# A layer's root product made one stage earlier and handed on through memory

### What does this kernel compute?

```python
h = jnp.maximum(_layernorm(x, axis=-1), 0.0)
x = x + alpha * (segment_mean(h[src] * edge_weight) @ W.T + b)      # layer 1, "weigh"
h = jnp.maximum(_layernorm(x, axis=-1), 0.0)
# layer 2, "norm" makes the inner _sage_conv and both products of the outer one
f = segment_mean(h[src]) @ W1l + h @ W1r + b1                        # 128 -> 256
f = relu((f - bn_mean) * rsqrt(bn_var + BN_EPS) * bn_gamma + bn_beta)
x = x + segment_mean(f[src]) @ W2l + f @ W2r + b2                    # 256 -> 128
```

### What does the change do?

Weigh transposes h itself (8 laps back), multiplies it by both halves of W1r (9 laps back) and ACT copies each half out of the one bank `pf`; SP stores 128x1024 a block to a new table `hw`. To free PSUM, weigh's two banks `paT` become one bank `pT` that both transposes share. Norm loads `hw` in place of `h2` blocks (the gathers still read `h2`), PE makes the neighbours' product alone, DVE adds it to the loaded half in place, and ACT reads that half from SBUF. Norm has one lap more, and its `fT` has four slots where it had two; its x load is issued two laps later.

```diff
--- before.py
+++ after.py
@@ -1402,6 +1402,13 @@
             laps(te, body, DEPTH, 8)
 
 
+def hidden(table, g):
+
+
+    first = g.n * -2 * P + (NG - 1) * 2 * P
+    return table[bass.ds(first, 2 * P), :].rearrange("(k p) j -> p k j", p=P)
+
+
 def weigh_layer(nc, a, c, s):
 
 
@@ -1417,16 +1424,21 @@
         rs = ph.sb("rs", [P, 2, 4 * Q])
         nb = ph.sb("nb", [P, 2, 4 * Q])
         ve, half, root = (ph.sb(n, [P, 4 * Q]) for n in ("ve", "half", "root"))
-        paT = [ph.ps(f"paT{k}") for k in range(2)]
+        hT = ph.sb("hT", [P, 2, Q * P])
+        hw = ph.sb("hw", [P, 4, 2, Q * P])
+        pT = ph.ps("pT")
+        pf = ph.ps("pf")
         pv = [ph.ps(f"pv{k}") for k in range(2)]
         loaded = Stream(ph, "loaded", 4)
         xo_stored = Stream(ph, "xo_stored", 8)
         h_stored = Stream(ph, "h_stored", 4)
+        hw_stored = ph.sems("hw_stored", 4)
+        ht_done, hT_done, root_done, hw_done = (ph.sem(n + "_done") for n in ("ht", "hT", "root", "hw"))
         blanked = ph.sem("blanked")
         names = ("agt", "agT", "lin", "r", "x", "nb", "h")
         agt_done, agT_done, lin_done, r_done, x_done, nb_done, h_done = (ph.sem(n + "_done") for n in names)
         block = ph.block()
-        DEPTH = 9
+        DEPTH = 10
 
         @block.sync
         def _(sp):
@@ -1441,9 +1453,14 @@
                     done(sp, h_done, g)
                     xo_stored.store(sp, s["x2"], xo, g)
                     h_stored.store(sp, s["h2"], h, g)
+                if g := t.at(10):
+                    sp.wait_ge(hw_done, g.n * 2 + 2)
+                    sp.dma_start(hidden(s["hw"], g), hw[:, g.slot(4)]).then_inc(hw_stored[g.slot(4)], 16)
             laps(sp, body, DEPTH, 4)
             xo_stored.end(sp)
             h_stored.end(sp)
+            for k in range(4):
+                sp.wait_ge(hw_stored[k], 16 * len(range(k, NG, 4)))
 
         @block.gpsimd
         def _(pl):
@@ -1485,11 +1502,23 @@
                 if g := t.at(1):
                     done(act, agt_done, g)
                     ahead(act, lin_done, g, 2)
-                    act.activation(agT[:, g.slot(2)], paT[g.slot(2)][:, :], ACT.Copy).then_inc(agT_done, 1)
+                    act.activation(agT[:, g.slot(2)], pT[:, :], ACT.Copy).then_inc(agT_done, 1)
+                for k in range(2):
+                    if g := t.at(9):
+                        act.wait_ge(root_done, g.n * 2 + (k + 1))
+                        if k == 0:
+                            g.emptied(act, hw_stored)
+                        act.activation(hw[:, g.slot(4), k], pf[:, :], ACT.Copy).then_inc(hw_done, 1)
+                    if k == 0 and (g := t.at(8)):
+                        done(act, ht_done, g)
+                        if not (isinstance(g.n, int) and g.n < 2):
+                            act.wait_ge(root_done, g.n * 2 - 2)
+                        act.activation(hT[:, g.slot(2)], pT[:, :], ACT.Copy).then_inc(hT_done, 1)
                 if g := t.at(7):
                     k, turn = g.slot(8), g.slot(8) // 4
                     act.wait_ge(nb_done, g.turn(4) + 1)
                     h_stored.drained(act, g)
+                    ahead(act, ht_done, g, 4)
                     for q in range(Q):
                         at = (g.slot(4)) * Q + q
                         last = act.activation(h[:, g.slot(4), q], xo[:, k, q], ACT.Relu,
@@ -1506,8 +1535,10 @@
                     m.tensor_block(te, until, g)
                 if g := t.at(1):
                     done(te, m.agg_moved, g)
-                    ahead(te, agT_done, g, 2)
-                    turned(te, paT[g.slot(2)], ag, g.slot(2), c).then_inc(agt_done, 1)
+                    ahead(te, agT_done, g, 1)
+                    if not (isinstance(g.n, int) and g.n < 8):
+                        te.wait_ge(hT_done, g.n - 7)
+                    turned(te, pT, ag, g.slot(2), c).then_inc(agt_done, 1)
                 if g := t.at(2):
                     done(te, agT_done, g)
                     ahead(te, r_done, g, 2)
@@ -1515,6 +1546,22 @@
                         last = te.matmul(pv[g.slot(2)][:, q * P:(q + 1) * P], agT[:, g.slot(2), q * P:(q + 1) * P],
                                          c["W1T"][:, :], start=True, stop=True)
                     last.then_inc(lin_done, 1)
+                for k in range(2):
+
+                    if g := t.at(9):
+                        if k == 0:
+                            done(te, hT_done, g)
+                        if not (isinstance(g.n, int) and g.n * 2 + k < 1):
+                            te.wait_ge(hw_done, g.n * 2 + k)
+                        te.matmul(pf[:, :], c["W1r"][:, k * P:(k + 1) * P], hT[:, g.slot(2)],
+                                  start=True, stop=True).then_inc(root_done, 1)
+                    if k == 0 and (g := t.at(8)):
+                        done(te, h_done, g)
+                        if isinstance(g.n, int) and g.n + 7 >= NG:
+                            te.wait_ge(agT_done, NG)
+                        else:
+                            te.wait_ge(agT_done, g.n + 8)
+                        turned(te, pT, h, g.slot(4), c).then_inc(ht_done, 1)
                 if g := t.at(0):
                     prepare(g)
             laps(te, body, DEPTH, 4)
@@ -1525,26 +1572,25 @@
 
     with Phase(nc, "norm") as ph:
         m = Merge(ph, c, s["h2"])
-        h = ph.sb("h", [P, 4, Q, D])
+        hw = ph.sb("hw", [P, 4, 2, Q * P])
         x = ph.sb("x", [P, 8, Q, D])
         ag = ph.sb("ag", [P, 2, Q, D])
         agT = ph.sb("agT", [P, 2, Q * P])
-        hT = ph.sb("hT", [P, 2, Q * P])
-        fT = ph.sb("fT", [P, 2, 2, Q * P])
+        fT = ph.sb("fT", [P, 4, 2, Q * P])
         mix = ph.sb("mix", [P, 4, Q, D])
         pT = ph.ps("pT")
         pf = ph.ps("pf")
         po = ph.ps("po", (P, 2 * GROUP))
-        h_loaded = Stream(ph, "h_loaded", 4)
+        hw_loaded = ph.sems("hw_loaded", 4)
         x_loaded = Stream(ph, "x_loaded", 8)
         mix_stored = Stream(ph, "mix_stored", 4)
         part_stored = Stream(ph, "part_stored", 8)
-        names = ("ht", "hT", "agt", "agT", "pre", "f", "prod", "mix", "part")
-        ht_done, hT_done, agt_done, agT_done, pre_done, f_done, prod_done, mix_done, part_done = (
+        names = ("sum", "agt", "agT", "pre", "f", "prod", "mix", "part")
+        sum_done, agt_done, agT_done, pre_done, f_done, prod_done, mix_done, part_done = (
             ph.sem(n + "_done") for n in names)
         blanked = ph.sem("blanked")
         block = ph.block()
-        DEPTH = 6
+        DEPTH = 7
 
         @block.sync
         def _(sp):
@@ -1552,11 +1598,12 @@
 
             def body(t):
                 if g := t.at(0):
-                    ahead(sp, ht_done, g, 4)
-                    h_loaded.load(sp, h, s["h2"], g)
+                    ahead(sp, f_done, Block(g.n * 2 + 1, 0, 0), 8)
+                    sp.dma_start(hw[:, g.slot(4)], hidden(s["hw"], g)).then_inc(hw_loaded[g.slot(4)], 16)
+                if g := t.at(2):
                     part_stored.drained(sp, g)
                     x_loaded.load(sp, x, s["x2"], g)
-                if g := t.at(6):
+                if g := t.at(7):
                     done(sp, mix_done, g)
                     mix_stored.store(sp, s["mix"], mix, g)
                     done(sp, part_done, g)
@@ -1571,9 +1618,13 @@
 
         @block.vector
         def _(dve):
-            dve.memset(h[:, 0, 2:4, :], 0.0)
             dve.memset(x[:, 0, 2:4, :], 0.0).then_inc(blanked, 1)
             until = m.vector_start(dve)
+
+            def add_root(g, k):
+
+                dve.wait_ge(pre_done, g.n * 2 + (k + 1))
+                dve.tensor_tensor(hw[:, g.slot(4), k], pf[:, :], hw[:, g.slot(4), k], ALU.add).then_inc(sum_done, 1)
 
             def body(t):
                 if g := t.at(0):
@@ -1582,7 +1633,9 @@
                     done(dve, agt_done, g)
                     ahead(dve, pre_done, Block(g.n * 2 + 1, 0, 0), 4)
                     dve.tensor_copy(agT[:, g.slot(2)], pT[:, :]).then_inc(agT_done, 1)
-                if g := t.at(4):
+                if g := t.at(3):
+                    add_root(g, 1)
+                if g := t.at(5):
                     k = g.slot(8)
                     x_loaded.landed(dve, g)
                     dve.tensor_tensor(x[:, k], x[:, k], over_q(c["b2"], P), ALU.add)
@@ -1590,30 +1643,33 @@
                     done(dve, prod_done, g)
                     dve.tensor_tensor(x[:, k], q4(po[:, :], 2 * D)[:, :, D:2 * D], x[:, k],
                                       ALU.add).then_inc(part_done, 1)
+                if g := t.at(2):
+                    g.filled(dve, hw_loaded)
+                    add_root(g, 0)
             laps(dve, body, DEPTH, 8)
 
         @block.scalar
         def _(act):
-            def body(t):
-                if g := t.at(4):
+            def unit(g, k):
+                act.wait_ge(sum_done, g.n * 2 + (k + 1))
+                if k == 0:
+                    ahead(act, prod_done, g, 4)
```

(38 more changed lines are left out.)

### What did one profiled run look like?

The page is one execution under the profiler, slowest core; times in us unless marked ns, Lnnn a source line. Parts: engine busy times, 40 slices in busy tenths (PEclk is TensorE's granted clock), DMA queues, the critical chain, the costliest instruction groups (busy, mean ns, idle before and its releaser), DMA issues. The chain is left out here.

```text
span 5584.2 us, 104588 instructions
## 1 busy us (share of the span) xinstructions
PE 4391.5 (79%) x21706; PEld 3070.5 (55%) x21707; DVE 2870.6 (51%) x10305; ACT 2541.7 (46%) x5981; POOL 2946.7 (53%) x2871
## 2 busy tenths in 40 slices
PE   1999488777777426667599999997889998769997
PEld 1888354444445325556566677774444444436665
DVE  3999267676776357778623333333333333313333
ACT  1999345455555234544333333333666666440000
POOL 3777588756788827346562223464312233507577
PEclk9999788787787558888899999998999999888898
DMA  3777446555555435555454444444878887647664
GB/s 70 268 274 272 122 106 159 139 134 131 138 136 130 89 89 152 152 147 155 123 149 122 121 124 128 134 122 125 291 274 286 287 291 276 219 184 210 192 198 126
DMA packets 1047375, 955.36 MB, mean 171 GB/s; under 512 B 79698, under 2 KB 883590, under 8 KB 1047054
## 3 DMA queue, kind: packets, MB, share of 16 engines
q1 hardware_dynamic: 921294, 771.59, 43.1%
q0 software_dynamic: 125760, 180.64, 14.4%
HBM read 413.83 MB, written 538.11 MB: 170 GB/s over the span
## 5 line engine op out<-in xcount | busy, mean ns | idle before, releaser
L834 POOL DMA_INDIRECT close_ring<-t_mix,const_gidx x391 | 385.8, 987 | 732.4 <-PE close_sums L905 548.7
L834 POOL DMA_INDIRECT norm_ring<-t_h,const_gidx x391 | 385.3, 985 | 632.5 <-PE norm_sums L905 477.4
L1795 PE MATMUL close_pr<-const_Wrel,close_hT 128*128 128x512 f32 x1568 | 706.2, 604 | 0.0
L1015 POOL DMA_INDIRECT attend_ring<-t_nodeq,const_qidx x392 | 625.3, 1595 | 119.4 <-issue 117.6
L834 POOL DMA_INDIRECT weigh_ring<-t_h,const_gidx x391 | 382.0, 977 | 381.8 <-PE weigh_sums L905 167.8
L1765 ACT ACTIVATE close_hr<-close_pr 128x512 f32<-128x512 f32 x784 | 468.3, 597 | 230.0 <-PE close_pr L1795 228.9
L834 POOL DMA_INDIRECT relate_ring<-t_hr,const_ridx x391 | 389.6, 996 | 300.8 <-ACTq L125 137.8
L999 POOL DMA_INDIRECT attend_ring<-t_node,const_gidx x392 | 404.9, 1033 | 248.8 <-issue 110.6
L1795 PEld LDWEIGHTS close_pr<-const_Wrel,close_hT 128*128 128x128 f32 x1568 | 297.1, 195 | 339.6 <-issue 333.5
L1116 PE MATMUL attend_sums<-attend_ring,attend_pick 128*128 x1568 | 433.9, 426 | 0.1
L905 PE MATMUL weigh_sums<-weigh_ring,weigh_pick 128*128 x1568 | 261.9, 335 | 216.6 <-DVE weigh_pick L861 164.0
(11 more groups left out here) (251 smaller groups left out, 9927.9 us busy)
## 6 DMA issues: line engine op xcount, KB each, us to landing
t_hr<-close_hr SPq DMA_DIRECT2D x97, 2048.0 KB
t_node<-enter_hp SPq DMA_DIRECT2D x97, 512.0 KB
t_h3T<-close_hT SPq DMA_DIRECT2D x98, 256.0 KB, 5.6
relate_hT<-t_h3T SPq DMA_DIRECT2D x98, 256.0 KB
enter_x<-in_x_dram SPq DMA_DIRECT2D x97, 256.0 KB
t_xb<-enter_xb SPq DMA_DIRECT2D x97, 256.0 KB, 2.4
t_nodeq<-enter_hq SPq DMA_DIRECT2D x97, 256.0 KB
attend_h<-t_node SPq DMA_DIRECT2D x97, 256.0 KB
```

The lines of the kernel that those rows point to most:

```text
L834: pl.indirect_dma_start(out=self.ring[:, (t % RING) * D:(t % RING + 1) * D], out_offset=None, in_=self.table[:, :], in_offset=bass.Indirec ...
L1015: pl.indirect_dma_start(out=self.ring[:, (t % RING) * 2 * D + D:(t % RING + 1) * 2 * D], out_offset=None, in_=self.side_table[:, :], in_of ...
L1795: te.matmul(pr[j % 3][:, :], hT[:, g.slot(4), (j // 2) * P:(j // 2 + 1) * P], c["Wrel"][:, (j % 2) * 4:(j % 2 + 1) * 4, :].rearrange("p r ...
```

### What were the times without the change?

| what | value |
|---|---|
| measured time, median of 3 | 5579.91 us (5573.49 to 5583.15) |
| profiled execution, its own time | 5586.17 us |
| its span | 5584.2 us, mean granted clock 0.885 |
| PE busy | 4391.5 us (79%) |
| DVE, ACT, POOL busy | 2870.6, 2541.7, 2946.7 us |
| bytes moved | 955.36 MB, mean 171 GB/s |
| weigh's scaled sums on ACT, first and last start | 2092.0 to 2766.3 us |
| norm's scaled sums on ACT, first and last start | 2800.0 to 3793.1 us |

### What was expected?

The prediction took TensorE to bound norm and no engine to be full in weigh. It summed 5580 - 200 (norm) + 90 (weigh) = 5470 us, range 5400 to 5550 us, with 0.91 on faster by over 0.2%.

### Faster or slower?

New time over old: 1.0141, so slower.

The kernel became slower: 5662.3 us median of 4 runs (5641.18 to 5667.29) against 5581.04 us (5573.49 to 5583.15, 4 runs) for the kernel before beside it, a ratio of 1.0141, 95% interval 1.0113 to 1.0169. The profiled execution has a span of 5664.2 us against 5584.2 us.

The account below looks back on a forecast made before the run.

Parts of the forecast that it names:

- norm is bound by TensorE: Norm stage: TensorE is busy for the whole of a 50 us window at clock 1.00; a block takes 10.02 us.
- the transposes and the two root products there: Norm: removing four transposes (0.49 us) and two root products (0.86 us each) takes 2.21 us a block off TensorE.
- The term: Norm's gain: 98 x (2.21 - 0.15), about 200 us off the kernel.
- the new waits: Norm: DVE's sum, bias, part, then ScalarE's mix must end before the next output product; 0.1 to 0.2 us allowed.
- most of the added work in weigh fits into idle time: Weigh, 6.9 us a block with no engine full: the moved work adds an estimated 0.9 us a block, 90 us.
- the wait for the single bank between the two root products: Weigh: the second root product waits for ScalarE to empty the bank the first filled; part of the 0.9 us a block.
- the slow side: Rival: weigh runs moved work at the lower clock, 490 us less 250 us idle; about 5620 us; slower by over 0.2%: 0.05.
- the added store fits: Weigh: storing 512 KB more a block lifts the DMA share from 50% to some 75%, which still fits.

### Why was the prediction wrong?

It forecast 5470 us, and the kernel took 5662.3 us. The main cause is a register load of TensorE's sequencer that became exposed in weigh. At the end of each lap the sequencer loads where the next group's rows and sums lie; the load takes 1.37 us, and with the small instructions around it the next product of sums starts 2.5 us after it begins. In the kernel before it began while earlier products still ran (at 2406.7 us, inside products of 2403.78 to 2407.2). The change put the second root product, with its wait for ScalarE's copy, ahead of it; the load then began 0.2 us after that product (2453.3 after 2453.10), the product covered about 1 us, and TensorE idled 1.62 us before the next sums although DVE's picks lay ready. Over the stage this idle time before the sums, which no other engine ended ("issue"), went from 14.6 to 146.3 us. Moving the load ahead of the root products, with nothing else changed, took the kernel to 5517.07 us, 1.0% faster than before (interval 0.9873 to 0.9923) where the change as made was 1.4% slower; weigh fell by 136.9 us and the span by 137.7 us. Holding the load back behind one more wait in the kernel before cost 101 us (5571.44 to 5672.88 us).

Point by point:

- That norm is bound by TensorE, and that the transposes and the two root products there cost 2.21 us a block: right. A block in the middle of norm went from 10.02 to 8.11 us. The term was given as 2.06 us a block over the stage, and measured 1.70 (993.1 to 828.3 us): 165 us and not 200. In mid-stage 0.15 us of the lack is seen: for the new waits 0.15 us a block was allowed, and they took some 0.3, as the output product waits for ScalarE's mix (22.2 us in the stage) and the neighbours' product for DVE's addition (7.6 us). The rest, 0.2 us a block, is not in the middle; the first windows of the stage after (3050 to 3200 us) had a granted clock of 0.93 to 0.97, where those of before had 0.97 to 1.00. That this explains the rest was not tested.
- That most of the added work in weigh fits into idle time, at 0.9 us a block: this is the step that failed, as 2.23 us were measured (6.95 to 9.18 us). It added up busy times of the engines (6.5 us for TensorE, 5.3 for DVE, 5.0 for ScalarE) under a period of 6.9 us and left the sequencer out, whose loads no busy share counts. None of the work went into idle time: over the stage TensorE was busy 4.62 us a block before and 6.90 after, and idle 2.33 before and 2.28 after. The waits for DVE's picks went away (164.0 to 10.8 us) and the exposed load took their place. With the load ahead of the root products weigh took 7.77 us a block, 0.82 us more than before and close to the 0.9 us forecast, and TensorE was idle 1.46 us a block. So the order cost 1.41 us a block, of which 0.8 us were idle time and 0.6 us products at a lower granted clock (0.89 in place of 0.97).
- That the wait for the single bank between the two root products matters: true, and small by itself. It was 29.6 us in the stage as changed; with the load early, leaving out the second product together with its wait gave 59 us (5517.07 to 5457.79 us), at a lower granted clock in the stage (0.92 in place of 0.97). But it is this wait that the load stood behind.
- That the slow side would come from the products at the lower clock, 5 us a block less 2.6 us that idle time takes up, at 5620 us: the side was named, and the mechanism wasn't. The net 2.4 us a block is near the 2.23 measured by luck. The granted clock in weigh rose, from 0.84 (2300 to 2700 us) to 0.91 (2300 to 2800 us); the added work took 2.28 us a block and not 5, and idle time took up nothing of it.
- That the added store fits: nothing contradicts it. The DMA share over the window at 2450 us was 0.55 after and 0.50 before, and in the faster kernel with the early load 0.66.
- Left out of the sum: the change between the stages. ScalarE's last step in weigh now stands nine laps back where it stood seven; its last copy starts at 3011.2 us, 39 us behind the last scaled sums, where before its last instruction started 18 us behind them (2784.2 us); from weigh's last scaled sums to norm's first went from 33.7 to 57.1 us, 23 us. It is the same with the early load (56.7 us).

By the measured sizes the sum is 5580 - 165 (norm) + 216 (weigh) + 23 (between them) = 5654 us, within 8 us of the 5662.3 us measured. Of the miss of 192 us weigh is 126, norm 35 and the change between the stages 23.

What stays open: 79.2 us of "issue" are left before the root products with the load early. No other place for the load was tried, nor was a second bank for the root products, which would take the wait away from in front of the load. How much of the gain is the load and how much the clock that rose with it was not separated. Which property of the wait holds the sequencer was not isolated either; the records show only that the load begins when the wait in front of it ends.

### What carries over to other kernels?

Before work is appended to a lap, look at what the engine's sequencer has to do at the end of it (register loads, branches): it is hidden only while queued work runs, and a wait put in front of it exposes it. Put such loads before the first wait on a result of the same lap. When a stage has no full engine, its period is set by an order of waits, and idle shares say how much work could fit, not that it will: here idle time stayed at 2.3 us a block, and only what it waited for changed. Look for "issue" before the instruction that should follow at once.

### What did the runs show of the hardware?

A load of 17 registers from a table in SBUF took 1.37 us and one of a single register 0.30 to 0.31 us, in weigh of the kernels before and after alike. With the code around them, the next product of sums came 2.5 us after the start of the longer load in the changed kernel and in the kernel before with the load held back, and in the kernel before as it was (2406.7 to 2409.16 us), where it cost nothing.

The Trainium skill, "Runtime: NRT & Kernel Launch", section on instruction fetch mechanics, gives a register load as about 200 ns a register, even in bulk; that would be 3.4 us here by estimate. The trace differs and decides: 1367 ns for 17 registers, 80 ns each (the page speaks of loads from HBM, and this table is in SBUF).

In the kernel before the sequencer went on to the load while the 16 matmuls of a product of sums were still in progress (2406.7 us inside 2403.78 to 2407.2). In two kernels the load began only when the copy of ScalarE that the wait ahead of it names had ended (copies ended at 2453.05 and 2452.81 us, loads began at 2453.3 and 2453.1 us). The Trainium skill, "Advanced Engine Details and Errata", section on sequencer and instruction queues, says that engine instructions are pushed into a queue and wait for their semaphores there, while the sequencer reads on; the first observation agrees with that, and the section does not say when a wait holds the sequencer, as the second shows.
